# First expert product with the weights stationary and its result left untransposed

### What is the reference?

```python
# second block: expert e of 4, W = ctx_2048[e], for Wg, Wu and Wd alike
g = jax.nn.silu(jnp.einsum('bsd,fd->bsf', hidden_states, Wg[e]))
u = jnp.einsum('bsd,fd->bsf', hidden_states, Wu[e])
y = jnp.einsum('bsf,df->bsd', g * u, Wd[e])
out = jnp.where((expert_ids == e)[..., None], y, out)
...
# third block: 8 experts, the two best per token, weighted
h = jnp.einsum('th,ehi->eti', x, fc1_w) + fc1_b[:, None, :]
h = jax.nn.gelu(h, approximate=False)
y = jnp.einsum('eti,eih->eth', h, fc2_w) + fc2_b[:, None, :]
out = jnp.einsum('eth,te->th', y, combine)
```

### What was edited?

In both expert stages the first product takes a 128x128 piece of the weights as its stationary side and the 128 turned token columns as the moving side: 48 matmuls of 128 columns in place of 12 of 512. Its result is the hidden block already turned (hidden unit on the partition), so the four transposes of the hidden rows are gone, and the high and low parts are taken from the activation's SBUF result instead of from PSUM. The bias of the first layer is then one column per 128 hidden units, laid out on the host. The expert number is read once per block, three matmuls into the second product of two blocks earlier, on TensorE, and once per block on VectorE; the loop of the third stage is written out on every engine, so the gather and scatter indices are used where they stand, without a copy. The split hidden block of the third stage has two buffers in place of one.

```diff
-    b1t = at(d, "fc1_bias_tile", [P, E3 * D // P], f32)
+    b1t = at(d, "fc1_bias_columns", [P, E3, C], f32)
...
-    hgT = at(c3, "hidden3_T", [P, 2, C * P], f16)
+    hgT = at(c3, "hidden3_split", [P, 2, 2, C * P], f16)
...
-            sp.dma_start(bias1[:, :, :], fc1_b.partition_broadcast(P)).then_inc(bias_in, 16)
...
+            def first_layer(dst, right, matrix, e, between=None):
+
+                for m in range(C):
+                    if m == 1 and between:
+                        between()
+                    cols = slice(m * P, m * P + P)
+                    for c in range(C):
+                        high, low = (matrix[:, ds(e, 1), n, c, cols].rearrange("p a n -> p (a n)") for n in range(2))
+                        pe.matmul(dst[:, cols], low, right[0][c], start=(c == 0), stop=False, skip_group_check=True)
+                        pe.matmul(dst[:, cols], high, right[0][c], start=False, stop=False, skip_group_check=True)
+                        last = pe.matmul(dst[:, cols], high, right[1][c], start=False, stop=(c == C - 1),
+                                         skip_group_check=True)
+                return last
...
             def z2(j):
-                exp_in = expert_of(eb2, eb2_done, j, E2)
                 pe.wait_ge(x2T_done, j + 1)
                 wait(pe, h2_done, j)
-                expert2(ps_h, x2T, exp_in).then_inc(z2_done, 1)
+                first_layer(ps_h, [[x2T[:, n, c, :] for c in range(C)] for n in range(2)], ctxw,
+                            experts2[j]).then_inc(z2_done, 1)
...
             def out2(j):
-                exp_out = expert_of(eb2, eb2_done, j, E2)
...
-                expert2(ps_o, hT, exp_out).then_inc(y2_done, 1)
+                expert2(ps_o, hT, experts2[j], lambda: load_expert2(j + 2)).then_inc(y2_done, 1)
...
-                if j < NB2:
-                    turn_hidden2(j)
...
+            def z3(j):
+                pe.wait_ge(xgT_lo, j + 1)
+                wait(pe, hb_done, j)
+                if j == 0:
+                    pe.wait_ge(w_lo, E3)
+                first_layer(ps_h, [[xgT[:, n, c * P:(c + 1) * P] for c in range(C)] for n in range(2)], wm,
+                            experts3[j]).then_inc(z3_done, 1)
+
+            def out3(j):
+                pe.wait_ge(hgT_lo, j + 1)
+                wait(pe, yb_done, j)
+                if j == 0:
+                    pe.wait_ge(w_lo, 2 * E3)
+                expert3(ps_o, hgT[:, j % 2, :, :], E3, experts3[j], lambda: load_expert3(j + 2)).then_inc(y3_done, 1)
...
-            with pe.Fori(4, 36, 4) as j:
-                for k in range(4):
-                    step3(j + k, k)
-            for j in range(36, NB3 + 1):
-                step3(j, j % 4)
+            for j in range(NB3 + 1):
+                if j < NB3:
+                    z3(j)
+                if j + 1 < NB3:
+                    turn_in3(j + 1)
+                if j >= 1:
+                    out3(j - 1)
...
+                act.wait_ge(hg_done, j + 1)
+                wait(act, y3_done, j - 1)
+                act.activation(hgT[:, j % 2, 0, :], hg[:, :], ACT.Copy, scale=h_scale).then_inc(hgT_hi, 1)
...
+            def biased_hidden3(j):
+                dve.wait_ge(z3_done, j + 1)
+                wait(dve, hg_done, j)
+                chunks = "p (c q) -> p c q"
+                bias = one(b1t[:, ds(experts3[j], 1), :]).unsqueeze(2).broadcast_to([P, C, P])
+                dve.scalar_tensor_tensor(hb[:, :].rearrange(chunks, c=C), ps_h[:, :].rearrange(chunks, c=C), undo[:, 0:1],
+                                         bias, ALU.mult, ALU.add).then_inc(hb_done, 1)
...
+            def low_hidden3(j):
+                dve.wait_ge(hgT_hi, j + 1)
+                dve.scalar_tensor_tensor(hgT[:, j % 2, 1, :], hg[:, :], h_scale, hgT[:, j % 2, 0, :],
+                                         ALU.mult, ALU.subtract).then_inc(hgT_lo, 1)
```

More of the change, by code:

```diff
@@ L98, in decoder_layer @@
     w3 = at(d, "weight_of_slot3", [P, NB3], f32)
-    idx_in = at(d, "rows_to_gather", [P, 4], i32)
-    idx_out = at(d, "rows_to_scatter", [P, 4], i32)
     bn = at(d, "bn_stats", [P, TB, 6], f32)
@@ L125, in decoder_layer @@
     undo = at(d, "undo", [P, 2], f32)
-    b1t = at(d, "fc1_bias_tile", [P, E3 * D // P], f32)
+    b1t = at(d, "fc1_bias_columns", [P, E3, C], f32)
+    b1sq = at(d, "fc1_bias_squares", [P, E3 * C], f32)
     csq = at(d, "ctx_square_sums", [P, E2], f32)
@@ L178, in decoder_layer @@
     c3 = (REG_C, REG_A, "moe")
-    bias1 = at(c3, "fc1_bias_rows", [P, E3, D], f32)
     bias2 = at(c3, "fc2_bias_rows", [P, E3, D], f32)
@@ L215, in decoder_layer @@
     ps_t, ps_y = (bank[3], bank[4]), (bank[5], bank[6])
-    ps_h, ps_o, ps_xt, ps_ht, ps_x3t, ps_lg, ps_route = bank[0], bank[1], bank[3], bank[2], bank[4], bank[5], bank[6]
+    ps_h, ps_o, ps_xt, ps_x3t, ps_lg, ps_route = bank[0], bank[1], bank[3], bank[4], bank[5], bank[6]
     ps_xt16 = ps_xt[:, :].bitcast(f16)
@@ L265, in decoder_layer @@
         z2_done = sem("z2_done"); sil_done = sem("sil_done"); h2_done = sem("h2_done")
-        ht2_done = sem("ht2_done"); hT_hi = sem("hT_hi"); hT_lo = sem("hT_lo")
+        hT_hi = sem("hT_hi"); hT_lo = sem("hT_lo")
         y2_done = sem("y2_done"); x2_done = sem("x2_done"); stats3 = sem("stats3"); mean3 = sem("mean3")
@@ L280, in decoder_layer @@
         xg_in = [sem(f"xg_in{n}") for n in range(4)]
-        idx3_set = sem("idx3_set"); idx3_out_set = sem("idx3_out_set")
         xt3_done = sem("xt3_done"); xgT_hi = sem("xgT_hi"); xgT_lo = sem("xgT_lo")
-        z3_done = sem("z3_done"); hb_done = sem("hb_done"); hg_done = sem("hg_done"); ht3_done = sem("ht3_done")
+        z3_done = sem("z3_done"); hb_done = sem("hb_done"); hg_done = sem("hg_done")
         hgT_hi = sem("hgT_hi"); hgT_lo = sem("hgT_lo"); y3_done = sem("y3_done")
@@ L351, in _ @@
             sp.dma_start(alpha_b[:, :], alpha.partition_broadcast(P)).then_inc(small_in, 16)
-            sp.dma_start(b1t[:, :], fc1_b.rearrange("e (a k) -> (e a) k", a=P // E3)).then_inc(bias_tile_in, 16)
+            sp.dma_start(one2(b1t[:, :, :].unsqueeze(1)), fc1_b).then_inc(bias_tile_in, 16)
             sp.wait_ge(zeroed, 1)
@@ L545, in _, with gather3, add3 @@
                 block_values(pool, g).then_inc(valued_by_pool, 1)
[L548 to L553, removed]
+            def gather3(j):
                 wait(pool, xt3_done, j - 3)
-                rows(idx_in, k, row3, j, idx3_set, j + 1)
                 waited()
[L557 to L563, removed]
+                pool.indirect_dma_start(out=xg[:, j % 4, :], out_offset=None, in_=x3_rows,
+                                        in_offset=bass.IndirectOffsetOnAxis(ap=row3[:, j:j + 1], axis=0),
+                                        ).then_inc(xg_in[j % 4], 16)
+            def add3(j):
                 pool.wait_ge(yw_done, j + 1)
@@ L566, in add3 @@
                 waited()
-                pool.indirect_dma_start(out=out, out_offset=bass.IndirectOffsetOnAxis(ap=idx_out[:, k:k + 1], axis=0),
-                                        in_=yb[:, k % 2, :], in_offset=None, compute_op=ALU.add).then_inc(added, 16)
+                pool.indirect_dma_start(out=out, out_offset=bass.IndirectOffsetOnAxis(ap=row3[:, j:j + 1], axis=0),
+                                        in_=yb[:, j % 2, :], in_offset=None, compute_op=ALU.add).then_inc(added, 16)
             pool.wait_ge(row3_done, 1)
@@ L572, in _ @@
             pool.wait_ge(x3_stored, 16 * NB2)
[L573 to L585, removed]
-                for k in range(4):
-                    step3(j + k, k)
-            for j in range(36, NB3 + 1):
-                step3(j, j % 4)
+            gather3(0)
+            gather3(1)
+            for j in range(NB3 + 1):
+                if j + 2 < NB3:
+                    gather3(j + 2)
+                if j >= 1:
+                    add3(j - 1)
             pool.wait_ge(added, 16 * NB3)
@@ L716, in _, with expert2 @@
                 units(b)
-            def expert2(dst, left, e):
+            def first_layer(dst, right, matrix, e, between=None):
[10 more added lines that the diff above has]
+                return last
+            def expert2(dst, left, e, between=None):
                 for c in range(C):
+                    if c == 1 and between:
+                        between()
                     last = three(dst[:, :], left[:, 0, c, :], left[:, 1, c, :],
@@ L722, in expert2, with load_expert2, load_expert3 @@
                 return last
-            def expert_of(table, table_done, j, n):
-                pe.wait_ge(table_done, 1)
-                return pe.value_load(table[0:1, ds(j, 1)], min_val=0, max_val=n - 1)
+            experts2, experts3 = {}, {}
+            def load_expert2(j):
+                if j < NB2:
+                    experts2[j] = pe.value_load(eb2[0:1, j:j + 1], min_val=0, max_val=E2 - 1)
+            def load_expert3(j):
+                if j < NB3:
```

(125 more changed lines are left out.)

### Where does the old version spend its time?

How to read it: one execution, slowest core, us unless ns; L and a number is a source line. 1 busy time by engine, 2 the same in 40 slices (tenths; PEclk the granted TensorE clock), 3 DMA queues, 4 the chain that set the end, 5 groups by cost and what they waited for, 6 DMA issues and landing times.

```text
span 700.6 us, 11044 instructions
## 1 busy us (share of the span) xinstructions
PE 603.4 (86%) x3084; PEld 380.0 (54%) x3085; DVE 441.3 (63%) x762; ACT 299.5 (43%) x424; POOL 229.0 (33%) x297
## 2 busy tenths in 40 slices
PE   2986998998997999999988424899999999999981
PEld 2865876876876555555554312454555555554540
DVE  6788688787797576677665494455555555545540
ACT  4635666666562476777664201322233222323220
POOL 2011112012013145444542323154445544454431
PEclk9999999899999999999999755999999999999996
DMA  8863645843115657766751702144444444444442
GB/s 299 320 223 120 245 178 181 297 180 122 61 60 183 244 187 282 275 257 247 279 213 46 299 15 61 27 78 80 86 90 78 82 79 90 90 74 78 87 61 30
DMA packets 46563, 104.85 MB, mean 150 GB/s; under 512 B 4864, under 2 KB 4864, under 8 KB 46272
## 3 DMA queue, kind: packets, MB, share of 16 engines
q0 software_dynamic: 14512, 40.38, 23.7%
q1 hardware_dynamic: 24624, 49.34, 19.5%
q10 hardware_dynamic: 7392, 14.68, 5.7%
HBM read 74.76 MB, written 29.62 MB: 149 GB/s over the span
## 4 chain that ended last, share of the span: by engine, by line
PE 61%; DVE 21%; ACT 6%; issue 6%; DMA 3%; POOL 2%; SPq 0%; DVEq 0%; POOLq 0%; ACTq 0%
PE bank L599 17%; PE bank L600 16%; PE bank L601 16%; PE bank L730 7%; DVE scan_state L1116 3%; PE bank L750 2%; DVE scan_state L1119 2%; DVE scan_input L1110 2%; DVE scan_state L1123 2%; DVE scan_input L1107 2%; DVE mixed_T L1126 2%; DMA x_rows<-x_rows_dram,rows_to_gather 2%; ACT sigmoid_o L940 1%; DMA attn_raw<-in_wfT 1%; PE bank L738 1%
## 5 line engine op out<-in xcount | busy, mean ns | idle before, releaser
L567 POOL DMA_INDIRECT out_rows<-y_rows,rows_to_scatter x39 | 62.3, 1599 | 116.2 <-DVE y_rows L1678 91.0
L599 PE MATMUL bank<-x_norm_T,attn_w 128*128 128x512 f32 x192 | 76.5, 399 | 8.4 <-ACT g_squared L948 4.5
L600 PE MATMUL bank<-x_norm_T,attn_w 128*128 128x512 f32 x192 | 75.4, 393 | 0.0
L601 PE MATMUL bank<-x_norm_T,attn_w 128*128 128x512 f32 x192 | 75.2, 392 | 0.0
L1047 ACT ACTIVATE hidden<-hidden_pre 128x512 f32<-128x512 f32 x39 | 24.5, 629 | 115.2 <-DVE hidden_pre L1667 115.2
L599 PE MATMUL bank<-expert_w,hidden_T 128*128 x156 | 59.4, 380 | 4.8 <-issue 2.6
L599 PE MATMUL bank<-expert_w,x_T 128*128 x156 | 60.9, 390 | 2.5 <-DVE x_T L1655 2.2
L600 PE MATMUL bank<-expert_w,x_T 128*128 x156 | 60.7, 389 | 0.0
L601 PE MATMUL bank<-expert_w,x_T 128*128 x156 | 60.4, 387 | 0.0
L600 PE MATMUL bank<-expert_w,hidden_T 128*128 x156 | 59.1, 379 | 0.0
L601 PE MATMUL bank<-expert_w,hidden_T 128*128 x156 | 59.1, 379 | 0.0
(11 more groups left out here) (271 smaller groups left out, 1414.7 us busy)
## 6 DMA issues: line engine op xcount, KB each, us to landing
to_measure<-in_expert_w ACTq DMA_DIRECT2D x14, 1024.0 KB, 5.4
raw<-in_expert_w SPq DMA_DIRECT2D x10, 1024.0 KB, 5.2
ctx_stage<-in_expert_w SPq DMA_DIRECT2D x6, 1024.0 KB, 5.1
attn_raw<-in_ctxT SPq DMA_DIRECT2D x4, 1024.0 KB, 13.3
x_residual<-in_x SPq DMA_DIRECT2D x16, 256.0 KB, 4.3
x_rows_dram<-x_residual SPq DMA_DIRECT2D x16, 256.0 KB, 4.3
fc_bias_rows<-in_fc_b SPq DMA_DIRECT2D x2, 2048.0 KB, 10.8
x_norm<-in_x SPq DMA_DIRECT2D x3, 1024.0 KB, 6.6
```

The costliest lines, as they stand in the source:

```text
L567: pool.indirect_dma_start(out=out, out_offset=bass.IndirectOffsetOnAxis(ap=idx_out[:, k:k + 1], axis=0), in_=yb[:, k % 2, :], in_offset=No ...
L599: pe.matmul(dst, lhs_lo, rhs[0], start=(n == 0), stop=False)
L600: pe.matmul(dst, lhs_hi, rhs[0], start=False, stop=False)
L601: return pe.matmul(dst, lhs_hi, rhs[1], start=False, stop=last)
```

### How fast was the old version?

| what | value |
|---|---|
| median of three runs | 703.15 us |
| the profiled execution, its own time | 702.48 us |
| span of its profile | 700.6 us |
| TensorE matmuls busy | 603.4 us (86%) |
| VectorE busy | 441.3 us (63%) |
| ScalarE busy | 299.5 us (43%) |
| GpSimd busy | 229.0 us (33%) |
| third stage, 520 to 680 us: TensorE busy | 157.5 of 160 us, granted clock 1.00 |
| third stage, 520 to 680 us: VectorE, ScalarE, GpSimd busy | 84.3, 45.7, 75.2 us |

### What was predicted before the run?

The prediction took TensorE to bound the third stage (busy 98% there). From 703 us it took 17.5 us for the third stage and 2 us for the second, about 684; it predicted 685 us, 8 times in 10 between 677 and 715.

### Did it help?

Change in run time: +8.2%.

The changed kernel takes 759.85 us (median of four, 757.33 to 761.98) against 702.84 us before in the same comparison: ratio 1.0818, 95% interval 1.0784 to 1.0852. The span of the profiled execution went from 700.6 to 759.0 us.

A forecast was written before the change was run, and what follows sets the result against it.

The forecast's parts named there:

- the overlap of register operations with matmuls: New first product: two register operations (92 ns) hide beside three pairs of weight load and matmul (168 ns).
- The rival named in the prediction: First product: 32 register operations of 46 ns don't overlap, 4.2 us a product, kernel about 770 us; chance of slower 0.25.
- The price of the array: New first product: 48 pairs of weight load and 128 moving columns at 56 ns make 2.7 us, 0.1 us more than before.
- What the removal of other work gives: Third stage, per block: hidden transposes gone 0.44 us, idle at reading the expert 0.25 us less.
- the forecast for the third stage: Third stage: about 0.6 us saved a block, 0.45 us of it counted, 39 times: 17.5 us.
- little gain there: Second stage: most of the saving becomes more wait for ScalarE; 0.1 us counted for 19 blocks, 2 us.
- the split input as the next limit: Third stage: next block's split input, ready only 0.8 us ahead of its product, becomes nearly last; 0.45 us counted, not 0.6.

### Why was the prediction wrong?

The forecast was 685 us, faster; the kernel takes 759.85 us, 57 us more than before.

**The main cause** is the pace of register operations on TensorE's instruction queue. The first product reads weights at an address that depends on the expert, and by the count in the traces every new address needs one register operation. With the weights stationary in 128-column pieces there are 32 addresses per product where there were 8, and they have to be supplied within the time of short matmuls. The number that shows it: with the same 48 matmuls and 0, 1, 2 or 3 register operations for every three of them the product took 2.68, 2.69, 3.99 and 6.04 us (medians), which is 16 times the larger of 0.168 us (three short matmuls back to back) and 0.125 us per register operation, to 1%. The change has two, and its 58 first products take 227.5 us in place of 155.4 us, 72 us more; with the address fixed and all else kept they took 160.5 us and the kernel 699.85 us in place of 759.85.

**The step that failed** was the overlap of register operations with matmuls. The prediction set two register operations at 46 ns each (92 ns) beside three pairs of weight load and matmul (168 ns) and took them for hidden. They do overlap, but they come 125 ns apart, 250 ns for the two. The 46 ns was the length of the record; the time until the next weight load could start is in no record. The trace of before could not give it: there two register operations stood beside three matmuls of 215 ns each, 250 ns beside 645, and nothing showed. The Trainium skill, "Perfetto Trace Analysis", section "Per-instruction lifecycle: what the profiler-reported window actually captures", says that for an instruction which the sequencer handles alone the profiler reports the execution only, and neither the fetch and decode ahead nor the steps behind. The trace agrees that the record is not the whole: 46 ns recorded, 125 ns from one to the next; which step takes the rest it doesn't show.

**The rival named in the prediction** was that nothing overlaps: 48 pairs at 56 ns plus 32 register operations at 46 ns, 4.2 us a product and 770 us for the kernel. It came near, but by another mechanism. Its sum would give 3.4 us with 16 register operations and 4.9 us with 48; measured were 2.69 and 6.04 us.

**The price of the array was right.** Pairs of a weight load and 128 columns were put at 56 ns from eight fp16 transposes, 2.7 us for 48; with the address fixed the product took 2.68 us. The Trainium skill, "TensorE: Matmul & The Clock Gate", section "Back-to-back issue gap", gives about 81 ns as the sustained price of such a pair; here 48 in a row kept 56 ns, so the measurement decides against it.

**What the removal of other work gives was right in kind and too high in the third stage.** Taking away the transposes of the hidden rows was put at 0.44 us a block, and reading the expert once per block at 0.25 us. TensorE's time in the third stage, from the first product of the first block to that of the last, each part counted up to the start of the next, so with the waits behind it:

| part of TensorE's work, third stage | before | changed kernel |
|---|---|---|
| first products | 103.1 us | 150.9 us |
| transposes of the input | 25.0 us | 20.3 us |
| second products | 96.1 us | 106.2 us |
| transposes of the hidden rows | 18.3 us | gone |
| all | 242.5 us | 277.3 us |

The transposes brought 18.3 us, as forecast (38 x 0.44 = 17). The input's transposes with the idle time behind them shrank by 4.7 us, half of 38 x 0.25, and the second products gave it back twice over. There the reading of the expert now stands behind three matmuls, and the matmul behind it comes 0.27 us late on average, against 0.05 us or less with the address fixed and with the old product. So the register operations use up the lead of the instruction queue, and three matmuls no longer cover the read. With the other parts of the change alone the kernel gained 13 us (690.41 against 703.7 us), but between the traces only 4.5 us of it lie in the third stage and 4.6 us in the second; that the forecast for the third stage was met by the whole is luck.

**The second stage does not hide the longer product.** The prediction counted little gain there, because TensorE waits for ScalarE before it transposes the normalized rows. That was right: from the start of a second product to those transposes TensorE took 59.6 us before and 57.9 us now, over the stage, though 8 us of transposes of hidden rows are gone from it. But the wait does not take up a longer first product, since ScalarE's chain starts from its end (ScalarE stood idle for it 30.6 us in the changed kernel between 310 and 400 us, 22.0 us before): first products went from 47.9 to 70.4 us and the stage from 7.99 to 8.91 us a block.

**Even without register operations the new form did not reach the forecast of 685 us.** At a fixed address the kernel took 699.85 us, 9 us more than with the old product form and the rest of the change. TensorE's matmuls then waited for gathered rows, 11.0 us between 450 and 670 us, against 2.8 us with the old product form. The forecast had named the split input as the next limit and left out the gather. That this wait makes up most of the difference is argued from the trace; no run removed it.

### What carries over to other kernels?

Before cutting a matmul with a run-time address into smaller ones, count the distinct addresses per matmul time: here they came one per 125 ns, and were free only while the matmuls beside them lasted longer. The record of a control operation is not its price; find the pitch of instructions where it is the limit, or build the smallest kernel that has one more of it. One block of a trace is a sample: the product of the block shown took 4.12 us, and the median of all 58 was 3.99. When a change has several parts, time the half that adds nothing to the critical engine by itself; here it was worth about 2%, and hidden under a loss of five times that.

### What did the runs show that was not expected?

- A register operation on TensorE's queue: 46 ns recorded, 125 ns from one to the next where they are the limit. Matmuls and weight loads themselves pass the queue at almost no cost: the weight load of a matmul that uses the same address again started 0.02 us after the one ahead, with a matmul between.
- The price is a threshold, not a sum: one per three short matmuls cost nothing in the product, the second 1.3 us, the third 2.05 us.
- The queue runs ahead while TensorE waits: after a wait for ScalarE the first two triples ran at 0.17 us, later ones at 0.25 us.
- 48 pairs of weight load and 128-column matmul into the same columns of one bank kept a pitch of 56 ns at a granted clock of 1.00.
- In the kernel with one register operation per three matmuls, TensorE waited 1.48 us and 0.58 us (until 609.55 and 611.43 us), and from 612 to 615 us the granted clock was 0.50 (1.2 GHz): matmuls of 512 columns came every 0.43 us in place of 0.215. With the address fixed it waited 1.78 and 0.48 us (until 602.27 and 604.05 us), and the granted clock from 604 to 609 us was 1.00.
